# One more table looked up on TensorE, a Gram buffer of one tile, and a reordered end

## The edit

Table 2's feature moves from the gathered set to the looked-up ones: the first set has five, the second four; 17 features are gathered. `gram` holds one tile and `z` two pairs by tile, so each tile is packed by itself with nine DMAs, and the first Gram copy of a tile waits for the pack of the tile before. The buffers of ids for the one-hot matrices go from four to three. Three table loads each now go through `gram` and a part of `embT` in the first stage. In the last pair, PE does the first transposes and the last Gram halves at other places, runs the dense layers of the first tile ahead of the second tile's Gram, and the last pack's nine DMAs are issued from three queues with three each. The last tile's first layer uses four PSUM banks and takes the `bottom` part ahead of the wait for the pack.

```diff
-SETS = ((12, 22, 19, 20), (8, 17, 26, 24))
+SETS = ((2, 12, 22, 19, 20), (8, 17, 26, 24))
-WIDE_SLOTS = 4
+WIDE_SLOTS = 3
-LAST_PACKS = {"sp": [... n % 3 < 2], "pool": [... n % 3 == 2]}
+LAST_PACKS = {q: TRIPLES[n::3] for n, q in enumerate(("sp", "act", "pool"))}
-        gram = sb("gram", [P, F, PAIR])
+        gram = sb("gram", [P, F, P])
-        z = sb("z", [P, CHUNKS, PAIR])
+        z = [sb(f"z{b}", [P, 2, CHUNKS, P]) for b in range(2)]
...
+            def pack(j, p):
+                if j >= 2:
+                    sp.wait_ge(h1_done, M1 * (j - 1))
+                sp.wait_ge(gram_moved, HALVES * (2 * j + p + 1))
+                for f, g, row, n in TRIPLES:
+                    sp.dma_start(z[j % 2][row:row + n, p], gram[g:g + n, f:f + CHUNKS, :]).then_inc(z_packed, 16)
+            for j in range(NPAIR_TILES):
+                pack(j, 0)
+                if 1 <= j < LAST:
                     sp.wait_ge(h1_done, M1 * j)
+                    load_bottom(j + 1, (j + 1) % 2)
+                if j < LAST:
+                    pack(j, 1)
             pack_last(sp, "sp")
...
                 if last:
+                    pe.wait_ge(y_ready, j)
+                    pe.wait_ge(looked_staged, NL * NWIDE)
+                    for m in range(M1):
+                        first_layer(m, CHUNKS, True, False)
                     for q in LAST_PACKS:
                         pe.wait_ge(last_packed[q], 16 * len(LAST_PACKS[q]))
...
-            look_up_phase(LAST)
             for h in range(HALVES):
-                grams(LAST, 0, h)
-            mlp(LAST - 1, 0, turn_of=LAST)
+                grams(LAST - 1, 1, h)
+            for g in range(NG - 1):
+                turn(LAST, 0, g)
+            def in_pair_before(step):
+                if step == M1 - HALVES - 1:
+                    turn(LAST, 0, NG - 1)
+                elif step < M1:
+                    if step >= M1 - HALVES:
+                        grams(LAST, 0, step - (M1 - HALVES))
+                else:
+                    turn(LAST, 1, step - M1)
+            def in_first_tile(step):
+                if step >= M1 - 1 and step - (M1 - 1) < 2:
+                    turn(LAST, 1, NG - 2 + step - (M1 - 1))
+            mlp(LAST - 1, 0, after=in_pair_before)
+            for g in range(M2, NG - 2):
+                turn(LAST, 1, g)
+            mlp(LAST, 1, P, 0, after=in_first_tile)
             for h in range(HALVES):
                 grams(LAST, 1, h)
-            mlp(LAST, 1, P, 0)
-            mlp(LAST + 1, 1, P, P, last=True)
+            mlp(LAST + 1, 1, P, 1, last=True)
...
-                if p == 0 and h == 0 and not first:
-                    act.wait_ge(z_packed, PACKED * i)
+                if h == 0 and not first:
+                    act.wait_ge(z_packed, PACKED * (2 * i + p))
```

More of the change, by code:

```diff
@@ L77 @@
 assert ZROWS <= P
-LAST_PACKS = {"sp": [x for n, x in enumerate(TRIPLES) if n % 3 < 2],
-              "pool": [x for n, x in enumerate(TRIPLES) if n % 3 == 2]}
+LAST_PACKS = {q: TRIPLES[n::3] for n, q in enumerate(("sp", "act", "pool"))}
 def tower(nc, bottomT, ids, ids_looked, tables, W1, b1, W2, b2, W3, out):
@@ L97, in tower @@
     HALF_CHUNKS = VCHUNKS // 2
-    SMALL_SLOTS = F * PAIR // (VCHUNKS * P)
+    SMALL_SLOTS = F * P // (VCHUNKS * P)
     assert VCHUNKS % 2 == 0
@@ L122, in tower @@
         bottom = [sb(f"bottom{b}", [P, PAIR]) for b in range(2)]
-        gram = sb("gram", [P, F, PAIR])
-        in_gram = gram[0:VROWS].rearrange("p f s -> p (f s)")[:, 0:SMALL_SLOTS * VCHUNKS * P].rearrange(
-            "p (n c d) -> p n c d", n=SMALL_SLOTS, c=VCHUNKS)
+        gram = sb("gram", [P, F, P])
+        z = [sb(f"z{b}", [P, 2, CHUNKS, P]) for b in range(2)]
         def small(n):
-            return in_gram[:, n % SMALL_SLOTS]
-        z = sb("z", [P, CHUNKS, PAIR])
+            at = n % (2 * SMALL_SLOTS)
+            room = (gram[0:VROWS] if at < SMALL_SLOTS else embT[0:VROWS, P:PAIR, :]).rearrange("p a b -> p (a b)")
+            at = at % SMALL_SLOTS * VCHUNKS * P
+            return room[:, at:at + VCHUNKS * P].rearrange("p (c d) -> p c d", c=VCHUNKS)
         w1 = sb("w1", [P, CHUNKS + 1, H1])
@@ L146, in tower @@
         y_ps = mlp_ps[0][0:1, 0:PAIR]
+        last_ps = mlp_ps + looked_ps
         ids_loaded = sem("ids_loaded")
@@ L208, in move_gram_half @@
             for c in quads:
-                s = P * p + (h * NQUAD + c) * PER_QUAD
+                s = (h * NQUAD + c) * PER_QUAD
                 ins = copy(gram[0:F, :, s:s + PER_QUAD],
@@ L223, in pack_last @@
         def pack_last(engine, queue):
-            engine.wait_ge(h1_done, M1 * LAST)
+            engine.wait_ge(h1_done, M1 * (LAST - 1))
             engine.wait_ge(last_moved, 2 * HALVES)
             for f, g, row, n in LAST_PACKS[queue]:
-                engine.dma_start(z[row:row + n, :, P:PAIR], gram[g:g + n, f:f + CHUNKS, P:PAIR]
+                engine.dma_start(z[LAST % 2][row:row + n, 1], gram[g:g + n, f:f + CHUNKS, :]
                                  ).then_inc(last_packed[queue], 16)
@@ L251, in _ @@
                 load_small(sp, SMALL_BY_ACT + n)
-            for n in range(SMALL_BY_ACT + WIDE_SLOTS, SMALL_SLOTS):
+            for n in range(SMALL_BY_ACT + WIDE_SLOTS, 2 * SMALL_SLOTS):
                 load_small(sp, n)
@@ L256, in _ @@
                 load_bottom(b, b)
-            for n in range(SMALL_SLOTS, NL):
-                sp.wait_ge(low_cast, n - SMALL_SLOTS + 1)
+            for n in range(2 * SMALL_SLOTS, NL):
+                sp.wait_ge(low_cast, n - 2 * SMALL_SLOTS + 1)
                 load_small(sp, n)
@@ L268, in _ @@
             sp.dma_start(w1[:, CHUNKS, :], W1[NPAIRS:NPAIRS + P, :]).then_inc(weights_loaded, 16)
-            def pack(j, moved, at=0, width=PAIR, b=None, first=False):
-                if not first:
-                    sp.wait_ge(h1_done, M1 * j)
[L272 to L286, removed]
+            def pack(j, p):
[7 more added lines that the diff above has]
+                if 1 <= j < LAST:
+                    sp.wait_ge(h1_done, M1 * j)
+                    load_bottom(j + 1, (j + 1) % 2)
+                if j < LAST:
+                    pack(j, 1)
             pack_last(sp, "sp")
@@ L381, in look_up_phase, with mlp, x_of, first_layer @@
                         turn(i, 0, m)
-            def mlp(j, b, width=PAIR, at=0, grams_of=None, turn_of=None, first=False, last=False):
+            def mlp(j, b, width=PAIR, tile=None, grams_of=None, turn_of=None, first=False, last=False, after=None):
+                def x_of(k, n):
+                    tiles = slice(0, 2) if tile is None else slice(tile, tile + 1)
+                    return z[b][0:n, tiles, k, :] if k < CHUNKS else bottom[b][:].rearrange(
+                        "d (t s) -> d t s", t=2)[:, tiles, :]
+                def first_layer(m, k, start, stop):
+                    n = chunk_rows[k]
+                    to = last_ps[m] if last else mlp_ps[m % 2]
+                    return pe.matmul(to[:, 0:width], w1[0:n, k, P * m:P * m + P], x_of(k, n), start=start, stop=stop)
+                if not last:
+                    pe.wait_ge(z_packed, PACKED * (2 * j + (2 if tile is None else 1)))
                 if last:
+                    pe.wait_ge(y_ready, j)
+                    pe.wait_ge(looked_staged, NL * NWIDE)
+                    for m in range(M1):
+                        first_layer(m, CHUNKS, True, False)
                     for q in LAST_PACKS:
                         pe.wait_ge(last_packed[q], 16 * len(LAST_PACKS[q]))
-                else:
-                    pe.wait_ge(z_packed, PACKED * (j + 1))
                 for m in range(M1):
@@ L393, in mlp @@
                         pe.wait_ge(y_ready, j)
-                    if m >= 2:
+                    if m >= 2 and not last:
                         pe.wait_ge(h1_ready, M1 * j + m - 1)
[L396 to L399, removed]
+                    for k in range(CHUNKS if last else CHUNKS + 1):
+                        mm = first_layer(m, k, k == 0 and not last, k == (CHUNKS - 1 if last else CHUNKS))
                     mm.then_inc(h1_done, 1)
@@ L404, in mlp @@
                         turn(turn_of, 1, m)
+                    if after is not None:
+                        after(m)
                 for m in range(M2):
@@ L415, in mlp @@
                             turn(turn_of, 1, g)
+                    if after is not None:
+                        after(M1 + m)
                 for k in range(M2):
@@ L489, in _ @@
                 build_onehot(0, n, 1, True)
-                if n == NL // 2:
+                if n == 2 * SMALL_SLOTS:
                     place_bottom(0, 0, True)
@@ L524, in _ @@
             turn_of_pair(LAST, 1, stage=False)
+            dve.wait_ge(z_packed, PACKED * (2 * LAST + 1))
             for h in range(HALVES):
@@ L567, in _ @@
                 stage_lookup(0, n, True, int(n + WIDE_SLOTS >= NL))
+                if n == FIRST[1] - 1:
```

(21 more changed lines are left out.)

## The computation

```python
# 2048 samples; 26 tables of 1000 to 125000 rows x 128; bottom is (2048, 128)
e = stack([tbl_f[ids[:, f]] for f in range(26)])          # embedding rows
all_emb = concatenate([bottom[:, None, :], e], axis=1)     # 27 features x 128
gram = einsum('bfd,bgd->bfg', all_emb, all_emb)            # 27 x 27 per sample
z = gram[:, upper triangle without diagonal]               # 351 numbers
h = concatenate([z, bottom], axis=1)                       # 479
h = relu(h @ W1 + b1)      # 512
h = relu(h @ W2 + b2)      # 256
y = h @ W3                 # 1
```

## Baseline

| what | before |
|---|---|
| median of 3 runs | 395.08 us (394.94 to 397.81) |
| the profiled execution | 397.84 us, span 396.0 us |
| PE busy | 321.9 us (81%) |
| DVE (VectorE) busy | 229.0 us (58%) |
| ACT (ScalarE) busy | 149.9 us (38%) |
| POOL (GpSimd) busy | 279.0 us (70%), 288 gathers |

### One profiled run, no edit

How to read it: one execution, slowest core, us unless ns; L and a number is a source line. 1 busy time by engine, 2 the same in 40 slices (tenths; PEclk the granted TensorE clock), 3 DMA queues, 4 the chain that set the end, 5 groups by cost and what they waited for, 6 DMA issues and landing times.

```text
span 396.0 us, 12415 instructions
## 1 busy us (share of the span) xinstructions
PE 321.9 (81%) x5364; PEld 253.6 (64%) x5364; DVE 229.0 (58%) x373; ACT 149.9 (38%) x280; POOL 279.0 (70%) x299
## 2 busy tenths in 40 slices
PE   0287777399998989699999979699999899449868
PEld 0165555377786768476867658476867677338657
DVE  1699999339368935588197806497297712211310
ACT  2224532345242534261525233261516243705232
POOL 5777777777777777777777777777777777777110
PEclk9999999679999999899999989899999999858998
DMA  5576774425422552226322632226323532232100
GB/s 135 180 185 189 191 201 102 132 53 131 124 68 56 131 126 68 56 61 165 80 66 65 163 85 68 56 63 164 81 66 75 150 83 68 62 89 55 43 21 0
DMA packets 32344, 39.15 MB, mean 99 GB/s; under 512 B 9274, under 2 KB 25313, under 8 KB 32292
## 3 DMA queue, kind: packets, MB, share of 16 engines
q0 software_dynamic: 9312, 18.94, 19.3%
q10 hardware_dynamic: 14038, 9.97, 10.3%
q1 hardware_dynamic: 8942, 9.47, 8.1%
HBM read 35.25 MB, written 0.01 MB: 89 GB/s over the span
## 4 chain that ended last, share of the span: by engine, by line
PE 30%; DVE 24%; POOL 15%; issue 12%; DMA 10%; SPq 7%; ACT 1%; POOLq 0%; DVEq 0%
DVE onehot L462 20%; POOL rows L310 15%; PE gram_ps L366 10%; PE mlp_ps L398 8%; PE looked_ps L340 7%; DMA ids_wide<-ids_looked 4%; DMA z<-gram 4%; SPq L276 3%; PE turned L352 3%; SPq L238 3%; DVE embT L220 3%; DMA rows<-tbl,ids_now 2%; DVE parts L480 1%; ACT gram L210 1%; SPq L228 1%
## 5 line engine op out<-in xcount | busy, mean ns | idle before, releaser
L310 POOL DMA_INDIRECT rows<-tbl,ids_now x288 | 275.1, 955 | 90.7 <-issue 84.2
L462 DVE TENSOR_SCALAR onehot<-ids_wide,row_number 128x513 fp32r<-128x513 int32 x256 | 172.4, 738 | 41.7 <-PE looked_ps L340 30.8
L340 PE MATMUL looked_ps<-onehot,parts 125*128 125x512 f32 x512 | 140.5, 419 | 29.9 <-DVE parts L480 24.3
L340 PEld LDWEIGHTS looked_ps<-onehot,parts 125*128 125x128 f32 x512 | 95.8, 197 | 58.5 <-issue 20.1
L220 DVE COPY embT<-turned 128x512 f32<-128x512 f32 (+2 forms) x84 | 48.4, 587 | 102.7 <-PE turned L352 102.7
L210 ACT COPY gram<-gram_ps 27x432 f32<-27x432 f32 x124 | 63.4, 511 | 78.2 <-PE gram_ps L366 77.1
L366 PE MATMUL gram_ps<-embT 128*27 128x27 f32 x4096 | 55.8, 198 | 26.8 <-issue 14.2
L366 PEld LDWEIGHTS gram_ps<-embT 128*27 128x27 f32 x4096 | 47.0, 108 | 41.7 <-issue 26.6
L352 PE MATMUL turned<-identity,rows 128*128 128x128 f32 x288 | 49.0, 284 | 10.1 <-DMA rows<-tbl,ids_now 8.2
L398 PE MATMUL mlp_ps<-z,w 126*128 126x256 f32 (+1 forms) x216 | 51.8, 379 | 5.2 <-DMA z<-gram 5.2
L352 PEld LDWEIGHTS turned<-identity,rows 128*128 128x128 f32 x288 | 35.9, 144 | 21.2 <-DMA rows<-tbl,ids_now 9.7
(11 more groups left out here) (20 smaller groups left out, 50.6 us busy)
## 6 DMA issues: line engine op xcount, KB each, us to landing
ids_wide<-ids_looked ACTq DMA_DIRECT2D x32, 256.5 KB, 5.2
rows<-tbl,ids_now POOLq DMA_INDIRECT x288
gram<-tbl SPq DMA_DIRECT2D x6, 500.0 KB
ids_wide<-ids_looked SPq DMA_DIRECT2D x4, 256.5 KB, 16.5
bottom<-bottomT SPq DMA_DIRECT2D x8, 128.0 KB, 2.4
gram<-tbl ACTq DMA_DIRECT2D x2, 500.0 KB
z<-gram SPq DMA_DIRECT2D x7, 78.0 KB
w<-W ACTq DMA_DIRECT2D x1, 512.0 KB
```

The lines of the kernel that those rows point to most:

```text
L310: pool.indirect_dma_start(rows[p][:, GATHERED.index(f), :], None, tables[f - 1], bass.IndirectOffsetOnAxis(ap=ids_now[:, slot, f - 1:f], a ...
L340: mm = pe.matmul(looked_ps[n % 2][:], parts[0:VROWS, n, part, HALF_CHUNKS * half + c, :], onehot[built(q, n, half) % BUILT][0:VROWS, c, 0: ...
L462: ins = dve.tensor_scalar(onehot[h % BUILT][:, c, :], ids_wide[:, n % WIDE_SLOTS, :, 0:RUN], row_number[:, k:k + 1], None, ALU.is_equal)
```

## A guess before measuring

GpSimd's gathers were full, but PE and VectorE just as full until late, with only the end bound by gathers. PE reaches the last lookup phase at about 353 us, plus 60 us for the rest: 413 us, range 402 to 422.

## Timing with the edit

Run time went up by 11.9%.

The changed kernel takes 444.02 us (median of four runs, 440.3 to 445.81), the kernel before 395.78 us beside it. The ratio is 1.119, 95% interval 1.112 to 1.126: 48 us slower. The profiled execution has a span of 442.7 us against 396.0, 46.7 us more.

A forecast was written before the change was run, and what follows sets the result against it.

The forecast's parts named there:

- forecast 353: PE comes to the last lookup phase at about 353 us instead of 334, because of the added lookup work.
- the 20 us of gathers: On GpSimd, 16 fewer gathers at 1.25 us take away 20 us, mostly lost because gathers wait for their group's transpose.
- The first stage costs 6.5 us more.: In the first stage a ninth feature costs VectorE eight one-hots and a cast, 6.5 us.
- Some risk of a late load: Three slots for ids add some risk that a load comes late; no time was given.
- The three later wide tiles cost 11 to 14 us together.: Each adds 16 lookup matmuls on PE, 4.2 us, or 5.4 where one-hots set the pace; less saved transposes, 11 to 14.
- the 2 us of saved transposes: In the three later wide tiles, about 2 us of transposes saved is subtracted from the added lookup cost.
- From the last phase on it is 60 us.: From the start of the last lookup phase to the end, counting overlaps, the rest takes 60 us.
- The pieces forecast: The end's parts: Gram and copy 7, pack 10, dense layers 18, wait 3, layers 7, Gram and copies 6, pack 5, layers 9.
- Three queues save 2 us of the last pack.: At the end, issuing the last pack from three queues saves 2 us, leaving 5.
- The rival named in the forecast: PE absorbs the lookup in waits counted as work, the last gather lands 20 us earlier: 384 us; faster by over 1%: 0.10.

## Review

### Why the prediction had the side right and the size wrong

The forecast was 413 us, in a range of 402 to 422; the kernel takes 444.02. The direction and the main mechanism were right, both large terms of the sum were too small, and the range too narrow. Of the 31 us that are missing, 16.5 are lost up to the last lookup phase (its start at 369.5 us, forecast 353), 13.2 behind it (73.2 us, forecast 60), and 1.3 are the difference between the profiled span (442.7 us), in whose marks the sum was made, and the median time. The last lookup phase is PE's stretch with the Gram of the last pair but one and the last pair's transposes; nothing is looked up in it.

**The main cause.** The ninth lookup is put on the path that already set the pace. Alone, with the old buffer and the old end, it took 431.25 us beside 397.22: 34 us of the 48. GpSimd's gathers were full before (288 at 1.25 us), but the path through PE and VectorE was full as well: in each stretch from 102.7 to 317.2 us PE was busy for 87 to 94% of the time. Up to the last lookup phase the 20 us of gathers that the change takes away shorten nothing: GpSimd is busy for 263.1 us instead of 279.0 and waits 42.1 us for transposes instead of 3.4. That phase starts at 369.5 us instead of 334.4. Behind it the gathers saved are worth something: with the ninth lookup alone the end took 54.6 us instead of 61.6. The reordered end used that up and more.

**"The first stage costs 6.5 us more."** It cost 9.6 us. The one-hots and the cast were sized right (in that stage VectorE is busy for 62.3 us instead of 55.7). The rest, 3.1 us, are two waits of VectorE (1.08 and 2.54 us) for ids, which with three slots are loaded only after a slot is free; its first wait for ids was 0.5 us shorter. "Some risk of a late load" was named and given no time.

**"The three later wide tiles cost 11 to 14 us together."** They cost 25.5 us. This step failed most. Stretches here run from the start of one pair's dense layers to that of the next, the first of them from the first Gram on. In the three stretches with five features to look up the growth was 11.6 + 9.7 + 4.6 = 25.9 us. Of it 4.52 + 2.37 + 2.66 = 9.6 us are again VectorE's waits for ids, the effect that had no term. The other 16.3 us are 7.1, 7.3 and 1.9 us. They are uneven because PE's gaps in "issue" (below) fall into other stretches than before. The price without waits and gaps is read from the kernel with nine id slots instead of three: its third long stretch, without a gap, takes 49.6 us, and the one of the kernel before that has no gap either 44.1 us. The 5.5 us are two runs of four one-hots at 2.7 us. There VectorE sets the pace (PE waits for its one-hots by up to 0.88 us), and the 2 us of saved transposes, which are PE's, bring nothing. With nine id slots VectorE's waits for ids in these stretches were gone and the kernel took 438.45 us, 5.6 us less, though its first stage was 5.2 us longer in the profile. Besides that, the stretches in which the second set is looked up became 5.0 us shorter. Most of this is the one-tile buffer's: with the buffer and the new end but without the ninth lookup they were 4.2 us shorter. The last stretch before the last phase became 4.6 us longer; in it PE stood for 3.35 us in "issue", before a halved clock.

**PE's gaps in "issue"**, time in which it waited for nothing that the profile shows. Their places follow the program. In this last stretch all four kernels with the ninth lookup stand for 2.9 to 3.4 us, behind 99 of the same 128 Gram matmuls. The two without it have no gap there, and stand for 2.1 and 3.0 us near 232 us instead, in the stretch that ends with the dense layers of pair four. The trace's DMA records fit one cause: in the six traces PE has 38 such gaps of over 1 us from 60 us on, and each ends 1.2 to 1.6 us after the end of a 16 KB packet of the instruction queue (in the changed kernel the packet starts at 351.6 us and takes 0.95 us, and PE goes on at 354.05). So the gaps look like waits for code to be loaded; no run tested this, and most of the 42 or 43 such packets of a trace have no gap behind them.

**"From the last phase on it is 60 us."** It was 73.2 us, where it had been 61.6. Piece by piece, forecast and measured: up to the dense layers of the pair before 17 and 15.9; these layers with a Gram between them 18 and 21.4; what is left of transposes and the wait for the one-tile pack 3 and 4.8; the first tile's layers 7 and 9.6; the last Gram and its copies 6 and 6.0; the last pack 5 and 5.6; the last layers and the store 9 and 9.9. The pieces forecast sum to 65, and 5 us were then taken off for overlaps that this order does not have. Of the other 8 us 6.9 are in the layers, above all in those behind a wait, where the granted clock was 0.63 to 0.74 of full.

**The reordered end is the second cause, and it was not seen as one.** The forecast priced its pieces but did not compare it with the old order. With the old order put back and all else kept, the kernel took 428.76 us, 15.3 us less. In the new order the first tile's layers, which had hidden the last pack, stand ahead of the last Gram. The pack then stands bare: PE waits 5.76 us for it. The same order also leaves PE nothing to do ahead of the dense layers of the pair before (7.53 us of waiting), and the first tile's layers wait 3.84 us for their own pack. One could think that the order only lost its use because GpSimd is no longer the limit. It is not so: without the ninth lookup, with 18 features gathered as before, buffer and end together cost 10.7 us as well (407.95 beside 397.22). There the new order did shorten PE's waits for gathered rows, from 8.2 to 4.3 us, but its waits for packs in the end grew from 1.7 to 12.8 us.

**"Three queues save 2 us of the last pack."** They saved 1.3 us. From the end of the copies the nine DMAs were issued within 2.4 us instead of 4.8, as forecast, but 1.1 us of this were lost again in the landing. The chain of waits shows it as follows (start us, us, what), in the changed kernel:

```profile
427.26 0.82 SPq L231
428.13 0.70 SPq L231
428.87 3.85 DMA z<-gram
432.76 2.93 PE mlp_ps L393 x12
```

From 428.87 us on, the start of the last issue that the chain follows, it takes 3.85 us until the landing, with three DMAs on each queue; with six and three DMAs on two queues it was 2.78 us before. The Trainium skill, page "DMA: Bandwidth & Descriptors", section "Anatomy of one DMA — SWDGE (gpsimd) path", puts the fixed part of a DMA that GpSimd issues at about 2.0 us. The packs here are issued by SyncE and ScalarE for the most part. The landings of 1.72 us of the two packs ahead of the last are near the page's figure, the 3.85 us are nearly twice it, and it does not tell them apart. More queues shortened the issue and not this part.

**The clock.** After waits of 7.53 and 5.76 us PE's first six or twelve matmuls took 2.93 us where they take 1.46 or 1.50 at a granted clock of 1.00, and the granted clock of those stretches lies between its two levels, 1.2 and 2.4 GHz. The Trainium skill, page "TensorE: Matmul & The Clock Gate", section "Part 1: The HAM clock gate (the "warmup" mystery)", says that "the default state is throttled, and activity releases the throttle". The traces agree: each pack left bare is paid for twice, by the wait and by the slow matmuls behind it. With the old order of the end the last layers ran at 1.00, and from their first matmul on `z` to the end it took 7.3 us instead of 9.9.

**The rival named in the forecast** was that PE absorbs the lookup in waits that had been counted as work (384 us). Nothing of it was seen: PE's waits within those stretches were of 3.1 us at most, and VectorE set their pace.

**The one-tile buffer** was suspected of costly waits for packs. In one place there is such a wait: ScalarE stands 8.25 us before a Gram copy at 97 us. But it stands there for 8.1 us without the ninth lookup as well, and the dense layers start only 1.4 us later than before. Up to the last phase buffer and packs cost nothing measurable: without the ninth lookup that phase starts at 332.5 us instead of 334.4.

Step by step the two causes add up so: the kernel before took 397.22 us, with the ninth lookup alone 431.25, with the one-tile buffer and the three queues too but the old order of the end 428.76, and with the new order 444.02 (this last in a series in which the kernel before took 395.78, 1.4 us less).

What stays open: why the loads of ids land later (7.3 to 7.6 us instead of 4.5 to 4.7), and VectorE so waits for them by 5.5 to 5.8 us each time, with the ninth lookup and the old buffer; why the last pack lands later from three queues; and how far the two causes overlap. Alone they cost 34.0 and 10.7 us, together 48.

### What to carry to other kernels

A full engine is not the only full one: before work moves off it, look at what the receiving engines do in the same stretch, and at which engine sets the pace there. Here taking 20 us off GpSimd cost 35 us on the path through PE and VectorE. An order that fills one wait has to be priced with what the old order hid: here the new one filled 3.9 us of waiting for gathered rows, in the kernel without the ninth lookup, and laid 11 us of waiting for packs bare. A smaller ring of buffers needs a price in the sum: the time from the slot's release, by an engine that works in order, to the landing, against the time until its next use.

### What was not expected of the hardware

PE at half clock behind the wait for the last pack added 2.6 us to the last layers alone (9.9 against 7.3 us at granted clocks of 0.74 and 1.00). And nine packing DMAs on three queues landed 3.85 us after the start of the last issue that the chain follows (3.83 and 3.93 us in two other kernels with this end), where six and three on two queues landed in 2.78 us, so that the saving of 2.4 us in issue was worth about 1.3 us. Gaps of 1 to 5 us in PE's row, called "issue", each end 1.2 to 1.6 us after a 16 KB packet of the instruction queue, and move to another place when the program changes.
